# A fused transformer block on eight cores: the FFN's rows left undivided, its second layer's weights centred once, and a new order of work

### Which function is being tuned?

```python
def layernorm(x):                       # over the 128 channels
    return (x - mean(x)) / sqrt(var(x) + 1e-5)
def pattention(x, K, V):
    return softmax(128 ** -0.5 * x @ K.T) @ V
def attn(x):
    h = layernorm(x)
    q, k, v = (pattention(h, K, V) for K, V in ((qK, qV), (kK, kV), (vK, vV)))
    o = pattention(causal_sdpa(16 heads of q, k, v), pK, pV) + x
    return pattention(layernorm(o), fK, fV) + o       # fK, fV have 512 rows
def quantize(W):                        # to -1, 0, 1
    return clip(round(W / (mean(abs(W)) + 1e-5)), -1, 1)
def ffn(x):                             # W1: 512 x 128, W2: 128 x 512
    return relu(x @ quantize(W1).T + b1) @ quantize(W2).T + b2

x = x + layernorm(attn(layernorm(x)))
x = x + layernorm(ffn(layernorm(x)))
```

### What does the change do?

A row's deviation no longer divides the row ahead of the FFN. The row goes in undivided, and its deviation (power 0.5 instead of -0.5, by GpSimd) is written beside it as one more channel. As the channels of a row add up to zero, channel 0 is left out: the transpose takes channels 1 to 127 and the deviation. The first layer's weights are made to match once: a matmul with a matrix of a shifted diagonal and -1 takes the weights of channel 0 off all others, ScalarE copies the result to W_one, and its last row is the bias. The up-matmul thus adds the bias times the deviation, and the Relu needs no bias. The whole FFN comes out multiplied by the deviation, which the last layernorm divides out again.

The second layer's quantized weights and its bias are centred once: ScalarE takes the sums of five blocks of 128 columns, GpSimd scales and adds them. So the output has a mean of zero, and one Square with a running sum on ScalarE gives its variance (an extra column carries the epsilon) where VectorE took statistics, aggregated and centred. VectorE's last step reads the output out of PSUM. GpSimd quantizes the second layer ahead of the first. All lists of steps and the table of banks are new; the diff shows the parts of them around the changed steps.

```diff
...
-        W_q = sb("W_q", [P, 2, FF])
+        W_q = sb("W_q", [P, FF], BF16)
...
+        W_one = sb("W_one", [P, FF])
+        shift = sb("shift", [P, P], BF16)
+        W_two = sb("W_two", [P, (FC + 1) * C + 1])
+        W_two_sum = sb("W_two_sum", [P, FC + 1])
+        W_two_nmean = sb("W_two_nmean", [P, FC + 1])
...
-            s.z_rstd = own("z_rstd", [P, NT])
-            s.z_ln = own("z_ln", [P, NT, C])
...
-            s.u_ln = own("u_ln", [P, NT, C])
+            s.u_sq = own("u_sq", [P, NT, C + 1])
...
-                    "down": lambda: s.dve_tail[t].at("u_centre")}[step]()
+                    "down": lambda: s.dve_tail[t].at("out")}[step]()
...
             def load_b():
-                load(b1_sb[:], b[:, 0:FC], b_loaded)
-                load(b2_sb[:], b[:, FC:FC + C], b_loaded)
+                sp.dma_start(W_one[P - 1:P].rearrange("o (a p) -> o a p", p=P), b[:, 0:FC].rearrange("p a -> a p").unsqueeze(0),
+                             allow_slow_non_contiguous=True).then_inc(b_loaded, 16)
+                sp.wait_ge(*pool_bias.at("eps"))
+                load(W_two[P - 1:P, FC * C:(FC + 1) * C], b[0:1, FC:FC + C], b_loaded)
...
+                bias = W_two[:, FC * C:]
+                nc.gpsimd.memset(bias, 0.0).then_inc(*pool_bias.done("zero"))
+                nc.gpsimd.memset(shift[:], 0.0).then_inc(*pool_bias.done("zero_shift"))
+                pool.wait_ge(*pool_bias.at("zero_shift"))
+                nc.gpsimd.affine_select(out=shift[:], in_=shift[:], compare_op=ALU.not_equal, fill=1.0, base=-1,
+                                        pattern=[[-1, P]], channel_multiplier=1).then_inc(*pool_bias.done("shift"))
+                nc.gpsimd.affine_select(out=bias[:, C:], in_=bias[:, C:], compare_op=ALU.not_equal, fill=(EPS * C) ** 0.5,
+                                        base=1 - P, pattern=[[0, 1]], channel_multiplier=1).then_inc(*pool_bias.done("eps"))
+                pool.wait_ge(*pool_bias.at("shift"))
+                nc.gpsimd.memset(shift[0:1, 0:P - 1], -1.0).then_inc(*pool_bias.done("first"))
...
-                nc.gpsimd.tensor_tensor(W_q[:, i, :], W_pos[:, i, :], W_neg[:, i, :], ALU.subtract)\
+                dst = (W_q[:], W_two[:, 0:FF])[i]
+                nc.gpsimd.tensor_tensor(dst, W_pos[:, i, :], W_neg[:, i, :], ALU.subtract)\
                     .then_inc(*pool_W.done(f"W{i + 1}"))
+            def w2_means_scale():
+                pool.wait_ge(*act_sums_two.at(f"sum{FC}"))
+                nc.gpsimd.tensor_scalar(W_two_nmean[:], W_two_sum[:], -1.0 / C, 0.0, ALU.mult, ALU.add)\
+                    .then_inc(*pool_layers.done("nmean"))
+            def centre_W2():
+                pool.wait_ge(*pool_layers.at("nmean"))
+                two = W_two[:, 0:(FC + 1) * C].rearrange("p (a c) -> p a c", c=C)
+                nc.gpsimd.tensor_tensor(two, two, W_two_nmean[:].unsqueeze(2).broadcast_to([P, FC + 1, C]), ALU.add)\
+                    .then_inc(*pool_layers.done("centred"))
...
-            def z_rstd(s, t):
+            def z_std(s, t):
                 pool.wait_ge(*s.dve_tail[t].at("z_var"))
-                nc.gpsimd.tensor_tensor(s.z_rstd[:, t:t + 1], s.z_var[:, t:t + 1], power[:, 0:1], ALU.pow)\
-                    .then_inc(*s.pool_tail[t].done("z_rstd"))
+                nc.gpsimd.tensor_tensor(s.x2_ln[:, t, C:], s.z_var[:, t:t + 1], power[:, 2:3], ALU.pow)\
+                    .then_inc(*s.pool_tail[t].done("z_std"))
...
             def ffn_rstd(s, t):
-                pool.wait_ge(*s.dve_tail[t].at("u_mv"))
-                nc.gpsimd.tensor_tensor(s.u_rstd[:, t:t + 1], s.u_mv[:, t, 1:2], power[:, 0:1], ALU.pow)\
+                pool.wait_ge(*s.act_tail[t].at("u_var"))
+                nc.gpsimd.tensor_tensor(s.u_rstd[:, t:t + 1], s.u_var[:, t:t + 1], power[:, 0:1], ALU.pow)\
...
-                (make_eps,), (make_ident,), (zero_masks,), (qkv_rstd, A), (qkv_rstd, B), (x1_rstd, B),
-                (make_row_mask,), (make_col_mask,), (x1_rstd, A), (keep_x1, A, 0), (keep_x1, A, 1), (keep_x1, B, 0),
-                (v_means_scale,), (keep_x1, B, 1), (centre_V, 0), (centre_V, 1), (quantize_neg, 0),
-                (quantize_pos, 0), (quantize, 0), (quantize_neg, 1), (quantize_pos, 1), (quantize, 1),
-                (proj_rstd, B, 0), (proj_rstd, A, 0), (proj_rstd, A, 1), (mix_rstd, B, 0), (z_rstd, B, 0),
-                (keep_x2, B, 0), (mix_rstd, A, 0), (proj_rstd, B, 1), (z_rstd, A, 0), (keep_x2, A, 0),
-                (mix_rstd, A, 1), (z_rstd, A, 1), (keep_x2, A, 1), (mix_rstd, B, 1), (z_rstd, B, 1),
-                (ffn_rstd, B, 0), (keep_x2, B, 1), (ffn_rstd, A, 0), (ffn_rstd, A, 1), (ffn_rstd, B, 1),])
+                (make_eps,), (make_ident,), (zero_masks,), (qkv_rstd, A), (qkv_rstd, B), (x1_rstd, A),
+                (keep_x1, A, 0), (make_row_mask,), (make_col_mask,), (x1_rstd, B), (keep_x1, B, 0), (v_means_scale,),
+                (keep_x1, B, 1), (keep_x1, A, 1), (centre_V, 1), (centre_V, 0), (quantize_neg, 1), (quantize_pos, 1),
+                (quantize, 1), (quantize_neg, 0), (quantize_pos, 0), (w2_means_scale,), (centre_W2,), (quantize, 0),
+                (proj_rstd, B, 0), (proj_rstd, A, 0), (mix_rstd, B, 0), (proj_rstd, A, 1), (z_std, B, 0),
+                (keep_x2, B, 0), (mix_rstd, A, 0), (proj_rstd, B, 1), (z_std, A, 0), (keep_x2, A, 0),
+                (mix_rstd, A, 1), (ffn_rstd, B, 0), (z_std, A, 1), (keep_x2, A, 1), (mix_rstd, B, 1), (z_std, B, 1),
+                (ffn_rstd, A, 0), (keep_x2, B, 1), (ffn_rstd, A, 1), (ffn_rstd, B, 1),])
...
+            def w2_means():
+                act.wait_ge(*pool_W.at("W2"))
+                act.wait_ge(b_loaded, 32)
+                for a in range(FC + 1):
+                    nc.scalar.activation(W_abs[:].rearrange("p i f -> p (i f)")[:, a * C:(a + 1) * C], W_two[:, a * C:(a + 1) * C], ACT.Copy,
+                                         accum_out=W_two_sum[:, a:a + 1]).then_inc(*act_sums_two.done(f"sum{a}"))
...
+            def u_var(s, t):
+                act.wait_ge(*s.pe_tail[t].at("down"))
+                nc.scalar.activation(s.u_sq[:, t, :], tile_bank(s, t, "down")[:, 0:C + 1], ACT.Square, scale=float(C) ** -0.5,
+                                     accum_out=s.u_var[:, t:t + 1]).then_inc(*s.act_tail[t].done("u_var"))
+            def fold_W1():
+                act.wait_ge(*pe_fold.at("shifted"))
+                copy(W_one[0:P - 1], bank_of(A, "shift")[0:P - 1]).then_inc(*act_fold.done("folded"))
             def ffn_relu(s, t, a):
-                act.wait_ge(b_loaded, 32)
                 step = ("up01", "up23")[a // 2]
                 act.wait_ge(*s.pe_tail[t].at(step))
-                nc.scalar.activation(s.hidden[:, a, tile(t)], tile_bank(s, t, step)[:, a % 2 * P:(a % 2 + 1) * P], ACT.Relu,
-                                     bias=b1_sb[:, a:a + 1]).then_inc(*s.act_tail[t].done(f"relu{a}"))
+                nc.scalar.activation(s.hidden[:, a, tile(t)], tile_bank(s, t, step)[:, a % 2 * P:(a % 2 + 1) * P], ACT.Relu)\
+                    .then_inc(*s.act_tail[t].done(f"relu{a}"))
...
-                (attn_exp, B, 0, 1), (attn_exp, B, 0, 2), (attn_exp, B, 0, 3), (attn_out, B, 0), (max_T, A, 1),
-                (attn_exp, A, 0, 0), (proj_o_T, B, 0), (attn_exp, A, 0, 1), (attn_exp, A, 0, 2), (attn_exp, A, 0, 3),
...
+                (attn_exp, B, 0, 1), (attn_exp, B, 0, 2), (attn_exp, B, 0, 3), (w2_means,), (attn_out, B, 0),
+                (max_T, A, 1), (attn_exp, A, 0, 0), (proj_o_T, B, 0), (attn_exp, A, 0, 1), (attn_exp, A, 0, 2),
+                (attn_exp, A, 0, 3), (fold_W1,), (proj_exp, B, 0), (attn_out, A, 0), (attn_exp, A, 1, 0),
...
+                (mix_exp, A, 1), (mix_lnT, B, 1), (ffn_relu, B, 0, 0), (ffn_relu, B, 0, 1), (mix_prob_T, A, 1, 0),
+                (mix_prob_T, A, 1, 1), (ffn_relu, B, 0, 2), (ffn_relu, B, 0, 3), (mix_exp, B, 1), (ffn_zT, A, 0),
+                (u_var, B, 0), (mix_prob_T, B, 1, 0), (mix_prob_T, B, 1, 1), (ffn_relu, A, 0, 0),
+                (ffn_relu, A, 0, 1), (ffn_relu, A, 0, 2), (ffn_zT, A, 1), (ffn_relu, A, 0, 3), (u_var, A, 0),
+                (ffn_relu, A, 1, 0), (ffn_relu, A, 1, 1), (ffn_relu, A, 1, 2), (ffn_relu, A, 1, 3), (ffn_zT, B, 1),
+                (u_var, A, 1), (ffn_relu, B, 1, 0), (ffn_relu, B, 1, 1), (ffn_relu, B, 1, 2), (ffn_relu, B, 1, 3),
+                (u_var, B, 1),])
...
-            def z_norm(s, t):
-                dve.wait_ge(*s.pool_tail[t].at("z_rstd"))
-                nc.vector.tensor_scalar(s.z_ln[:, t, :], s.x2_ln[:, t, :], s.z_rstd[:, t:t + 1], None, ALU.mult)\
-                    .then_inc(*s.dve_tail[t].done("z"))
-            def u_stats(s, t):
-                dve.wait_ge(*s.pe_tail[t].at("down"))
-                nc.vector.bn_stats(s.u_stats[:, t, 0:6], tile_bank(s, t, "down")[:, 0:C]).then_inc(*s.dve_tail[t].done("u_stats"))
-            def u_mv(s, t):
-                dve.wait_ge(*s.dve_tail[t].at("u_stats"))
-                dve.wait_ge(*pool_eps.at("eps1"))
```

(133 more changed lines are left out.)

118 lines of the change are left out of this document (29 added, 89 removed).

### What does the profiler show before the change?

One profiled execution on the slowest core, in us unless ns is written; L12 is line 12 of the kernel. 1 busy time (PEld: TensorE's weight loads), 2 busy tenths in 40 slices (PEclk: granted clock), 3 DMA queues, 4 the chain that ended last, 5 costly groups with the idle time before them and its releaser, 6 DMA issues.

```text
span 68.4 us, 2101 instructions; the slowest of 8 cores (67.5 to 68.4 us)
## 1 busy us (share of the span) xinstructions
PE 60.6 (89%) x808; PEld 49.1 (72%) x808; DVE 49.7 (73%) x167; ACT 44.0 (64%) x127; POOL 31.8 (46%) x57
## 2 busy tenths in 40 slices
PE   3999997999849789997899999999999999999800
PEld 3977666898648468684777785777696889999600
DVE  4878899769949999997963027648878765677360
ACT  3999399699401156249799999973866398444400
POOL 5504889945499999900003000033347535384230
PEclk9999999999999999999999999999999999999996
DMA  0797943276265050000000000000000000001111
GB/s 0 227 192 210 304 150 88 58 226 161 48 197 153 5 150 18 5 5 10 0 0 14 0 0 10 0 0 0 0 0 0 10 0 0 0 0 38 55 27 38
DMA packets 5514, 4.10 MB, mean 60 GB/s; under 512 B 608, under 2 KB 5024, under 8 KB 5504
## 3 DMA queue, kind: packets, MB, share of 16 engines
q1 hardware_dynamic: 5088, 3.71, 19.6%
q10 hardware_dynamic: 416, 0.26, 1.2%
HBM read 1.90 MB, written 0.26 MB: 32 GB/s over the span
## 4 chain that ended last, share of the span: by engine, by line
PE 49%; DVE 20%; DMA 11%; issue 5%; SPq 4%; POOL 4%; ACT 3%; POOLq 1%; DVEq 0%
PE bank L1073 9%; PE bank L929 8%; DMA strips<-kq_parts 6%; PE bank L1133 6%; DVE a_nmax L782 6%; PE bank L1117 5%; DMA x_in<-in_x 5%; PE bank L1054 4%; PE bank L1150 3%; ACT probs L612 3%; SPq L393 3%; PE bank L1165 3%; PE bank L946 3%; PE bank L1004 2%; DVE q_nmax L736 2%
## 5 line engine op out<-in xcount | busy, mean ns | idle before, releaser
L782 DVE TENSOR_REDUCE a_nmax<-bank 128x2 f32<-128x512 f32 (+1 forms) x24 | 15.2, 679 | 1.5 <-PE bank L1025 1.3
L612 ACT ACTIVATE probs<-bank 128x512 f32<-128x512 f32 x24 | 12.8, 604 | 2.4 <-PE bank L1054 2.4
L511 POOL TENSOR_TENSOR p_rstd<-p_var,power 128x1 f32<-128x1 f32 x4 | 2.2, 556 | 16.7 <-DVE p_var L821 16.7
L946 PE MATMUL bank<-ones 128*128 128x128 f32 x58 | 9.9, 288 | 0.0
L946 PEld LDWEIGHTS bank<-ones 128*128 128x128 f32 x58 | 8.5, 198 | 1.3 <-DVE a_nmax L782 0.2
L652 ACT ACTIVATE hidden<-bank,b_sb 128x128 f32<-128x128 f32 x16 | 4.9, 367 | 3.0 <-PE bank L1150 3.0
L1073 PE MATMUL bank<-probs,v_head 128*32 128x128 f32 x192 | 6.5, 276 | 0.0
L588 ACT ACTIVATE q_exp<-bank,q_bias,q_rstd 128x128 f32<-128x128 f32 x12 | 5.4, 462 | 1.6 <-DVE q_bias L742 1.1
L1073 PEld LDWEIGHTS bank<-probs,v_head 128*32 128x32 f32 x192 | 4.9, 109 | 0.8 <-issue 0.4
L941 PE MATMUL bank<-ones 128*128 128x128 f32 x16 | 3.8, 431 | 1.0 <-DVE ones L688 1.0
L1150 PE MATMUL bank<-zT,W_q 128*128 128x128 f32 x32 | 4.7, 276 | 0.0
(11 more groups left out here) (126 smaller groups left out, 152.9 us busy)
## 6 DMA issues: line engine op xcount, KB each, us to landing
strips<-kq_parts SPq DMA_DIRECT2D x11, 128.0 KB, 2.2
W_sb<-in_W SPq DMA_DIRECT2D x1, 512.0 KB, 6.1
pfV_sb<-in_pfV SPq DMA_DIRECT2D x1, 320.0 KB, 7.0
pfKT_sb<-in_pfKT SPq DMA_DIRECT2D x1, 256.0 KB, 6.2
out<-x_out SPq DMA_DIRECT2D x4, 64.0 KB, 1.6
KT_sb<-in_KT SPq DMA_DIRECT2D x1, 192.0 KB, 3.5
V_sb<-in_V SPq DMA_DIRECT2D x1, 192.0 KB, 4.3
masks<-masks SPq DMA_DIRECT2D x3, 64.0 KB, 2.0
```

Of the source, the lines that this page charges most:

```text
L612: nc.scalar.activation(dst, bank_of(s, f"col{u}", g)[:].rearrange("p (a b) -> p a b", a=G), ACT.Exp)\
L782: nc.vector.tensor_reduce(s.a_nmax[:, t, g, js[0]:js[-1] + 1], bank_of(s, f"row{u}", g)[:].rearrange("p (a b) -> p a b", a=len(js)), axis= ...
L946: mm(bank_of(A, name)[:, 0:P], ones[:], ones[:], start=True, stop=True)
```

### What were the times without the change?

| | us |
|---|---|
| three runs, median | 69.95 |
| three runs, lowest and highest | 69.94, 71.02 |
| profiled execution, its own time | 70.23 |
| profiled execution, span of the slowest core | 68.4 |

### What was expected?

TensorE, busy from 40 to 61 us, was taken to set the pace. ScalarE's +1.1 and +0.5, less 0.8 absorbed, 0.3 from the row chain and 0.4 from the last tile, gave about +0.1: 70.05 us, range 68.9 to 71.3.

### Did it help?

Change in run time: +7.2%.

| | before | after |
|---|---|---|
| median of the runs, us | 70.38 | 76.07 |
| ratio to the kernel before, 95% interval | | 1.072 (1.067 to 1.078) |
| profiled execution, its own time, us | 70.23 | 75.63 |
| its span on the slowest core, us | 68.4 | 73.6 |

The changed kernel is 7% slower. In some executions a few cores run at a lower clock and the time is longer; the ratios compare only the fast executions of both kernels, so 1.072 is not the quotient of the two medians.

The account below looks back on a forecast made before the run.

Parts of the forecast that it names:

- TensorE's full stage sets the pace: From 40 to 61 us TensorE is busy every microsecond, so most VectorE work removed there is not on the path.
- Five sums on ScalarE: Between first exponentials and the copy that waited 1.20 us: 5 x 0.45, about 2.3 us; about 1.1 us sticks out.
- The copy of the folded weights: On ScalarE, where it is nearly full: adds about 0.5 us, as wide as one of four exponentials taking 2.06 us.
- The Square for the statistics at the end: At the very end, one Square of about 0.45 us replaces statistics of 0.30 and 0.20 us: about even.
- 0.8 us is absorbed: Fill matmuls ahead of the next tiles and the new order take 0.8 us off the added ScalarE time.
- 0.7 us won back at the row chain and the last tile: At the end: 0.3 us from the shorter row chain, 0.4 us from an earlier last tile.
- one of the terms to be absorbed: The sums of the second weights on ScalarE, forecast to stick out by about 1.1 us before absorption.
- the two gains: Shorter row chain before the last transpose, 0.3 us; earlier last tile, its variance no longer behind output statistics, 0.4 us.
- at worst 1.7 us later: Start of TensorE's full stage if sums delay the copy and the other sequence's exponentials, unabsorbed: 1.1 and 0.5, with waits.
- the slow case of 71.65: Strongest way to slower: TensorE's full stage starts 1.7 us later, giving 71.65 us; slower by over 2% had chance 0.13.

### Why was the prediction wrong?

The main cause of the 7% is a load that the change brought in and the forecast did not price. To have the first layer's bias as the last row of the weights, it loads 512 values of 4 bytes one by one into a single partition. The next transfer on SyncE's queue then took 3.82 us to issue (0.23 us with the bias laid out as a row), the causal masks' transfers, five loads further on in the same queue, started at 13.78 instead of 10.01 us, and TensorE, which takes its steps in order, stood idle for 2.51 us in the stage of the q and k projections. On five of eight cores its granted clock fell to half for some microseconds, and the slowest core sets the time. Three runs show it: with the bias as a contiguous row the changed kernel took 71.7 us (ratio 1.012, 1.000 to 1.024); with the scattered load issued late it took 71.1 us (1.011, 1.007 to 1.015); and the old kernel with nothing but this load added took 76.5 us (1.085, 1.076 to 1.095).

The Trainium skill, DMA: Bandwidth & Descriptors, section "Rules for kernel authors", says that a last dimension that is not contiguous turns into one descriptor per element, and advises to rearrange it. The trace agrees: the changed kernel moved 5,743 packets, the same kernel with the contiguous row 5,229, which is 514 fewer.

The steps of the prediction, one by one:

- **TensorE's full stage sets the pace, and the work taken from VectorE is mostly off the path: right.** From the first exponential to VectorE's last step every core needed 41.31 to 41.34 us before and 41.41 to 41.53 after; with the scattered load issued late it was 41.41 to 41.47, with the contiguous row 41.31 to 41.66. 3.6 us less of VectorE's work bought nothing there.
- **Five sums on ScalarE, at 0.45 us each, stick out by 1.1 us in front of the copy behind the first exponentials: mis-sized.** They were priced from an exponential with its accumulator read. They start 0.29 us apart (31.73, 32.02 us), 1.5 us in all, and the copy had waited 1.20 us for TensorE anyway. The copy starts 3.39 us behind the first exponential with the sums and 3.27 without them, so 0.12 us comes through. The other sequence's first exponential comes 5.97 instead of 5.65 us behind, but it does so without the sums too; that delay belongs to the rest of the change.
- **The copy of the folded weights costs 0.5 us of ScalarE: right in size.** It takes 0.50 us from its start to the next (38.05 to 38.55 us).
- **The Square for the statistics at the end is about even: nearly right.** From the start of the statistics to the last step it was 1.19 us (64.84 to 66.03), from the start of the Square 1.03 us (70.18 to 71.21).
- **Of these terms, 0.8 us is absorbed and 0.7 us won back at the row chain and the last tile, so +0.1 us is left: right as a net, by luck in its parts.** The stage from the first exponentials on did grow by 0.1 us. But one of the terms to be absorbed was a tenth of its forecast size, and no run separates the two gains.
- **TensorE's full stage starts when it did, at worst 1.7 us later and then because of ScalarE's sums: this step failed, and with it the range.** The first exponentials came 5.1 us later, ahead of every sum. The forecast's sum had no term for any load and none for the stage ahead of the exponentials; 70.05 us and even the slow case of 71.65 leave them out; measured were 76.07. The 512 pieces of the new load, its place ahead of five loads and the masks on one queue, and the order of TensorE's steps behind the masks were there to read, though no row gave the price of such a load.
- **No term stood for the clock either.** In the changed kernel the granted clock was 0.50 from 20 to 24 us, the lower of its two levels (1.2 of 2.4 GHz), after an idle gap of 2.5 us on the slowest core; cores whose clock stayed at 1.000 finished in 70.4 to 70.7 us, those at 0.953 and 0.954 in 73.2 and 73.6. With twelve useless matmuls put into the gap all eight cores of the profiled execution kept 1.000, and the ratio fell from 1.072 to 1.046. The Trainium skill, TensorE: Matmul & The Clock Gate, section "HAM oscillation — how this bites in real kernels", describes a kernel whose matmuls stop for longer waits for a DMA and then run at the lower clock; the trace agrees, and shows it after waits of 2.2 to 2.6 us.

What stays open is the last per cent. With the scattered load issued late the changed kernel is still 1.1% slower (1.007 to 1.015). Most of that is lost in the early stage too, and not on one core by chance: over the eight cores the first exponential starts at 23.75 to 24.69 us before, at 24.05 to 25.64 with the load issued late and at 23.88 to 26.20 with the contiguous row. TensorE's first mask matmuls start at 13.60 to 14.15 us before and at 14.37 to 16.21 in these two runs, with waits for the masks of at most 0.36 us, so the loss lies ahead of them. The order of the steps there is also new, on GpSimd for one; which part of it costs the time was not tried.

### What carries over to other kernels?

A load is priced by its pieces and by what stands behind it on its queue, not by its bytes: 2 KB in 512 pieces cost six per cent of the time here, and nothing that could be measured when issued 30 us later, with nothing behind it on the queue for 20 us. If a layout makes a load element-wise, change the layout on the host's side or issue it where nothing urgent follows. And on the cores where TensorE stood idle for 2.2 to 2.6 us, the idle time was not the whole price: matmuls behind it ran at a lower clock, and filling the gap with useless ones gave 2.6 points of the 7.2 back.

### What did the runs show of the hardware that was not expected?

- The issue of a scattered load is cheap (0.69 us); it is the next issue on the same queue that takes 2.6 to 4.1 us on the eight cores, though it moves only 512 bytes (0.23 us behind the contiguous row).
- Within one execution the wait for the masks and the clock go together core by core. The cores that waited 1.2 and 1.3 us kept 1.000; those that waited 2.2 to 2.6 us came to 0.953 to 0.976. So waits that differ by a microsecond from core to core came with spans that differ by three (70.4 and 73.6 us), and the slowest core is what counts.
- The clock did not always fall at once. On two cores it fell near 17 us, while TensorE still waited, and the mask matmuls behind the wait took 0.61 us. On three others they took 0.40 or 0.41 us, as on the cores that kept their clock, and the fall came near 19 us, when TensorE had been at work again for about 2 us: six matmuls of ones at 19.55 to 20.82 us took 1.49 us there, against 0.83.
